# One-hots of the first capsule pass built transposed on ScalarE instead of turned on TensorE

**Trace summary.** One profiled execution on the slowest core, in us unless ns is written; L12 is line 12 of the kernel. 1 busy time (PEld: TensorE's weight loads), 2 busy tenths in 40 slices (PEclk: granted clock), 3 DMA queues, 4 the chain that ended last, 5 costly groups with the idle time before them and its releaser, 6 DMA issues. The chain is left out here.

```text
span 6165.5 us, 123417 instructions
## 1 busy us (share of the span) xinstructions
PE 3928.7 (64%) x27584; PEld 3416.4 (55%) x27585; DVE 3726.5 (60%) x9113; ACT 1637.0 (27%) x4022; POOL 4575.5 (74%) x5214
## 2 busy tenths in 40 slices
PE   1555555455555477777789889946666654666765
PEld 1444445445445365655578878845555553555554
DVE  6333333565665677777877787765555555555555
ACT  1000000111212333333455565531111113222222
POOL 6777777677777677777778878857777775777776
PEclk9766666666666688888899999977777777888887
DMA  4222222222222355555578777732222221222222
GB/s 123 68 70 69 68 69 67 62 69 69 68 69 68 110 173 170 171 169 170 169 240 251 231 216 249 248 106 68 69 68 70 69 68 54 71 71 71 69 71 95
DMA packets 447304, 697.73 MB, mean 113 GB/s; under 512 B 89485, under 2 KB 204570, under 8 KB 446282
## 3 DMA queue, kind: packets, MB, share of 16 engines
q0 software_dynamic: 127616, 263.32, 15.8%
q10 hardware_dynamic: 210816, 255.92, 12.8%
q1 hardware_dynamic: 108746, 177.24, 9.0%
HBM read 506.58 MB, written 189.53 MB: 113 GB/s over the span
## 5 line engine op out<-in xcount | busy, mean ns | idle before, releaser
L758 POOL DMA_INDIRECT u_parts<-table,src x3128 | 2958.6, 946 | 1063.8 <-issue 952.6
L834 PE MATMUL ps_sum<-u_parts,onehot 128*128 x2928 | 657.4, 396 | 693.1 <-SPq L587 554.6
L1370 DVE SCALAR_TENSOR_TENSOR onehot<-dst,minus_row,beside 128x512 f32<-128x512 f32 x1100 | 817.4, 744 | 362.3 <-issue 304.3
L834 PEld LDWEIGHTS ps_sum<-u_parts,onehot 128*128 128x128 f32 x2928 | 576.1, 292 | 777.6 <-issue 777.1
L758 POOL DMA_INDIRECT ring<-table,src x782 | 749.9, 959 | 264.3 <-issue 237.8
L834 PEld LDWEIGHTS ps_sum<-msg,onehot 128*128 128x128 f32 x4896 | 700.7, 215 | 323.3 <-issue 153.6
L834 PE MATMUL ps_u<-u_parts,onehot 128*128 x2928 | 535.3, 343 | 516.4 <-SPq L587 449.6
L834 PE MATMUL ps_sum<-msg,onehot 128*128 128x128 f32 x4896 | 760.1, 304 | 141.7 <-DVE msg L456 98.0
L834 PEld LDWEIGHTS ps_u<-u_parts,onehot 128*128 128x128 f32 x2928 | 473.1, 246 | 566.3 <-issue 565.5
L1663 DVE TENSOR_TENSOR zu<-ps_u,ring 128x512 f32<-128x512 f32 x732 | 503.1, 687 | 350.2 <-SPq L587 196.3
L884 PE MATMUL ps_u<-u_parts,hots 128*128 x5856 | 489.2, 235 | 56.4 <-ACT hots L1140 39.6
(11 more groups left out here) (205 smaller groups left out, 6481.5 us busy)
## 6 DMA issues: line engine op xcount, KB each, us to landing
ring<-z_rows SPq DMA_DIRECT2D x392, 256.0 KB, 3.5
hot_rows<-hots ACTq DMA_DIRECT2D x244, 256.0 KB
hots<-hot_rows ACTq DMA_DIRECT2D x244, 256.0 KB, 3.3
z_rows<-ring SPq DMA_DIRECT2D x196, 256.0 KB, 2.1
u_parts<-table,src POOLq DMA_INDIRECT x3128, 2.5
table<-hots ACTq DMA_DIRECT2D x122, 256.0 KB
wide<-hot_rows ACTq DMA_DIRECT2D x122, 256.0 KB, 3.3
wide_t<-hot_rows ACTq DMA_DIRECT2D x122, 256.0 KB, 3.4
```

What stands on the lines that cost most here:

```text
L758: nc.gpsimd.indirect_dma_start(out=slot(p, c % slots)[:, t * P:(t + 1) * P], out_offset=None, in_=tables[p], in_offset=bass.IndirectOffset ...
L834: last = nc.tensor.matmul(sums[k % len(sums)][:, 0:P], lhsT=(onehot[:, k % HOTS, :, :] if hots_of is None else hots_of)[:, t, :], rhs=rows ...
L1370: V.scalar_tensor_tensor(out=buffers[k % len(buffers)], in0=per_row(dst[:, ds(chunk * TILES, TILES)], [P, TILES, P]), scalar=minus_row0[:, ...
```

**Old kernel.**

- time, median of 3 (lowest to highest): 6168.0 us (6166.79 to 6170.35)
- profiled execution, its own time: 6167.24 us
- its span: 6165.5 us
- POOL busy: 4575.5 us (74%)
- PE busy: 3928.7 us (64%)
- DVE busy: 3726.5 us (60%)
- ACT busy: 1637.0 us (27%)
- gathers of CAPS1, first to last start: 2094.7 to 3081.8 us
- TensorE's mean granted clock: 0.782

**Computes.**

```python
z = xc[src]                      # xc: normalised features, 8 capsules of 16
u = xc
for _ in range(3):
    p = einsum('ecd,ecd->ec', z, u[trg])
    p = softmax(p, axis=1)
    msg = z * p[:, :, None]
    u = segment_sum(msg, trg)
    u = l2norm(u + xc)
```

**Change tried.** The destinations of each chunk come a second time, in another order, from `dst_turned`, one row of 512 for each chunk. For every step of CAPS1 a DMA on ScalarE's queue spreads that row over all 128 partitions. ScalarE makes the transposed one-hot from it with two operations: the square of destination minus node number, then relu(1 - square). The transposes on TensorE and ScalarE's copy out of PSUM are gone, and with them one step of lag: u is formed in the step itself. The two PSUM banks that are free now hold u, which is four deep. The block sums of CAPS1 use the two halves of the two sum banks, four places in all. Messages use four buffers instead of two. TensorE's sum lags five steps instead of three and VectorE's addition eight instead of five; the piecewise normalisation after CAPS1 is placed six steps later.

```diff
+            def spread_chunk(s, k, chunk):
+                act.dma_start(spread[:, k % 2, :], dst_turned_in[ds(chunk, 1), :].partition_broadcast(P))\
+                   .then_inc(spread_in[k % 2], 16)
...
                 if have(0):
                     if not (s.fixed and s + 0 < HOTS):
                         act.wait_ge(hots_saved[k % HOTS], s.in_rounds(16, 0))
+                        act.wait_ge(u_ready, s + (G + 1 - HOTS))
+                    act.wait_ge(spread_in[k % 2], s.in_rounds(32, 16 * (k % 4 // 2) + 16))
+                    turn = hots[:, k % HOTS, 1, :]
+                    nc.scalar.activation(turn, spread[:, k % 2, :], ACT.Square,
+                                         bias=minus_block[:, ds(s + 0, 1)]).then_inc(squared_t, 1)
+                    act.wait_ge(squared_t, s + 1)
+                    if not (s.fixed and s + 2 >= STEPS):
+                        spread_chunk(s, k, chunk(-2))
+                    nc.scalar.activation(turn, turn, ACT.Relu, bias=1.0, scale=-1.0).then_inc(hot_t_ready, 1)
                     act.wait_ge(hot_ready, s + (G + 1))
                     nc.scalar.activation(hots[:, k % HOTS, 0, :],
                                          first_hots[k % LOADED].rearrange("p t f -> p (t f)"),
                                          ACT.Copy).then_inc(hot16_ready, 1)
-                if have(2):
-                    save(s.back(2), k - 2)
                 if have(1):
-                    act.wait_ge(turned, s + G)
-                    nc.scalar.activation(hots[:, (k - 1) % HOTS, 1, :], ps_t[(k - 1) % 2][:, :], ACT.Copy)\
-                      .then_inc(hot_t_ready, 1)
-                if have(2):
-                    act.wait_ge(logit_ready, s + (G - 1))
-                    nc.scalar.activation(prob[:, k % 2, :], logit[:, k % 2, :], ACT.Exp)\
+                    save(s.back(1), k - 1)
+                    act.wait_ge(logit_ready, s + G)
+                    nc.scalar.activation(prob[:, (k - 1) % 2, :], logit[:, (k - 1) % 2, :], ACT.Exp)\
                       .then_inc(prob_ready, 1)
...
                         if p == CAPS1:
-                            pe.wait_ge(hot16_ready, s + (G + 1))
-                            for t in range(TILES):
-                                last = nc.tensor.transpose(ps_t[k % 2][:, t * P:(t + 1) * P],
-                                                           hots[:, k % HOTS, 0, t * P:(t + 1) * P],
-                                                           ident16[:, :])
-                            last.then_inc(turned, 1)
+                            pe.wait_ge(hot_t_ready, s + (G + 1))
...
+        four_us = (ps_u[0], ps_u[1], ps_a, ps_b)
+        u_banks = {CAPS1: four_us, CAPS2: ps_u, CAPS3: ps_u}
+        def pair_place(k):
+            return ps_sum[k // 2 % 2][:, k % 2 * P:(k % 2 + 1) * P]
...
-        SUM_LAG = {CAPS1: 3, CAPS2: 4, CAPS3: 4}
+        SUM_LAG = {CAPS1: 5, CAPS2: 4, CAPS3: 4}
...
-                        if (p - a) * STEPS + (s + 0) == CHUNKS + 7 + (q + 1) * PIECE + d:
+                        if (p - a) * STEPS + (s + 0) == CHUNKS + (13 if n == 1 else 7) + (q + 1) * PIECE + d:
...
-                lag = SUM_LAG[p] + 2 if p == CAPS1 else 3
-                back = 1 if p == CAPS1 else 0
-                near, far = 1 + back, 2 + back
+                lag = SUM_LAG[p] + 3 if p == CAPS1 else 3
+                near, far = 1, 2
...
-                        message(V, two, chunk(far), share_p[two]).then_inc(msg_ready, 1)
+                        dve.wait_ge(step_summed, s + (G + 1 - far - len(messages_at)))
+                        message(V, (k - far) % len(messages_at), chunk(far), share_p[two]).then_inc(msg_ready, 1)
```

More of the change, by code:

```diff
@@ L58, in tiles_before, with build @@
     return uses_before(p, j, GATHERS) * TILES - ends * (TILES - LAST_TILES)
-def build(nc, x_in, src_in, dst_in, dst_rows_in, row_last_in, last_row_in, last_col_in, attr_rows, w1, b1, w2, b2, w_mean, b_mean,
+def build(nc, x_in, src_in, dst_in, dst_turned_in, dst_rows_in, row_last_in, last_row_in, last_col_in, attr_rows, w1, b1, w2, b2, w_mean, b_mean,
           w_edge, b_edge, w_out, b_out, gamma, beta, out):
@@ L116, in build @@
         attr = sb("attr", [TILES * D_EDGE, FAR * P])
+        spread = sb("spread", [P, 2, TILES * P], i32)
         attr_t = sb("attr_t", [P, 2, P])
@@ L125, in build @@
         key_col = sb("key_col", [P, 2])
-        tmp_row = sb("tmp_row", [1, CHUNKS], i32)
+        tmp_row = msg[0:1, 0, 0:CHUNKS].bitcast(i32)
         tmp_col = sb("tmp_col", [P, 2], i32)
-        low_row = sb("low_row", [1, CHUNKS])
+        low_row = msg[0:1, 1, 0:CHUNKS]
         low_col = sb("low_col", [P, 2])
@@ L166, in build @@
         beside = psum("beside", [P, 512])
-        ps_t = [bank[:, :].bitcast(bf16)[:, 0:TILES * P] for bank in (ps_a, ps_b)]
         iota_p = beside[:, 0:P]
@@ L206, in build @@
         tabs_ready = sem("tabs_ready")
+        rows_minus = sem("rows_minus")
         bounds_loaded = sem("bounds_loaded")
@@ L224, in build @@
         share_ready = sem("share_ready")
-        turned = sem("turned")
+        spread_in = [sem(f"spread_in{i}") for i in range(2)]
+        squared_t = sem("squared_t")
         hot_t_ready = sem("hot_t_ready")
@@ L355, in over_steps @@
         def over_steps(eng, engine, body, lag, unroll=UNROLL, fixed=1, reach=None, ends=0, tables=True,
-                       before=None, behind=None, tail=True):
+                       before=None, behind=None, tail=True, onward=0):
             reach = lag if reach is None else reach
@@ L376, in rounds @@
                 old_chunks = values(STEPS - past, past) if old else None
-                chunks = values(s0 - back if back else s0, back + n)
+                more = onward
+                if isinstance(s0, int):
+                    more = min(onward, STEPS - s0 - n)
+                chunks = values(s0 - back if back else s0, back + n + more)
                 for k, s in enumerate(steps_from(eng, s0, n)):
@@ L733, in make @@
                             .to_broadcast([P, 2 * TILES, CAPS]), ALU.mult).then_inc(share_ready, 2)
[L734 to L738, removed]
+                    pool.wait_ge(step_summed, s + (G + 1 - len(messages_at)))
                     pool.wait_ge(share_ready, s + (G + 1))
@@ L826, in multiply_rows, with sum_step @@
                 last.then_inc(row_mm, UNROLL)
-            def sum_step(s, k, p, rows, sums=ps_sum, read=step_added, hots_of=None):
+            def sum_step(s, k, p, rows, sums=ps_sum, read=step_added, hots_of=None, place=None):
                 pe.wait_ge(hot_ready, s + (1 + STEPS * p))
-                if not (s.fixed and s + STEPS * p < len(sums)):
+                if place is not None:
+                    pe.wait_ge(read, s + (STEPS * p - 2 - k % 2))
+                elif not (s.fixed and s + STEPS * p < len(sums)):
                     pe.wait_ge(read, s + (STEPS * p + 1 - len(sums)))
                 for t in range(TILES):
-                    last = nc.tensor.matmul(sums[k % len(sums)][:, 0:P], lhsT=(onehot[:, k % HOTS, :, :] if hots_of is None else hots_of)[:, t, :],
+                    last = nc.tensor.matmul(sums[k % len(sums)][:, 0:P] if place is None else place, lhsT=(onehot[:, k % HOTS, :, :] if hots_of is None else hots_of)[:, t, :],
                                             rhs=rows(t), start=(t == 0), stop=(t == TILES - 1))
@@ L866, in body @@
                         if p == CAPS1:
-                            pe.wait_ge(hot16_ready, s + (G + 1))
-                            for t in range(TILES):
-                                last = nc.tensor.transpose(ps_t[k % 2][:, t * P:(t + 1) * P],
-                                                           hots[:, k % HOTS, 0, t * P:(t + 1) * P],
-                                                           ident16[:, :])
-                            last.then_inc(turned, 1)
+                            pe.wait_ge(hot_t_ready, s + (G + 1))
                         else:
                             pe.wait_ge(hots_loaded[hot_pair(n, k)], hots_there(s, n))
[L875 to L881, removed]
+                        banks = u_banks[p]
+                        if p > CAPS1 or have(len(banks)):
+                            pe.wait_ge(zu_ready, s + (G + 1 - len(banks)))
+                        parts = parts_flat[:, ds(block_of(s, chunk(0)) * (3 * P), 3 * P)]
+                        at = k % HOTS if p == CAPS1 else hot_pair(n, k)
                         for t in range(TILES):
@@ L884, in body @@
                                 last = nc.tensor.matmul(
-                                    ps_u[(k - back) % 2][:, t * P:(t + 1) * P],
+                                    banks[k % len(banks)][:, t * P:(t + 1) * P],
                                     lhsT=hot_pairs[at][:, 1, t * P:(t + 1) * P],
@@ L894, in body @@
                         sum_step(s.back(lag), k - lag, p,
```

(26 more changed lines are left out.)

**Predicted.** The prediction took GpSimd's gathers to bound the changed pass, making its term 0; at the hand-over, 3 to 6 us gained against 2 to 5 us lost gave near -2 us: 6168 - 2 = 6166 us, range 6154 to 6178.

**After the run.** About level: a run takes 0.18% more time than it did.

The changed kernel takes 6178.7 us (median of 39 runs, 6175.7 to 6183.0) against 6168.0 us before (39 runs, 6164.4 to 6170.5): 10.7 us more, a ratio of 1.0018 with a 95% interval of 1.0013 to 1.0022. It is a little slower, clear of noise. The profiled execution's span went from 6165.5 to 6174.6 us, 9.1 us more.

The account below looks back on a forecast made before the run.

Parts of the forecast that it names:

- GpSimd's gathers bound the changed pass, and the work taken from TensorE and given to ScalarE is worth 0 there: CAPS1: 782 gathers of 0.95 us, 0.30 us apart, set the pace; other engines only gain idle time, so 0 us.
- A square and a relu of 0.6 us each: ScalarE in CAPS1: the two new operations, with the other copy and exponential, take about 2.1 us a step, under 4.0.
- The spread rows fall on queues that the gathers do not wait for: CAPS1 DMA: 256 KB of spread destinations a step use queues the gathers' issue does not wait for; 0 us inside the pass.
- One step less ends the drain 3 to 6 us sooner: Hand-over from CAPS1 to CAPS2: one step less from one-hot to message ends the drain some 3 to 6 us sooner.
- Later sums, later loads and the moved normalisation cost 2 to 5 us together: Start of CAPS2: sums two steps later, one-hots loaded behind them, six normalisation steps moved in; about 2 to 5 us lost.
- The strongest way to the slower side, 6183 us: CAPS2's loads wait for later sums, its start slips some 10 us, normalisation adds 5 us; slower had chance 0.12.

**Why the prediction was wrong.**

The forecast was 6166 us, no measurable change, with a range of 6154 to 6178 us. The time is 6178.7 us, 0.7 us outside, and the kernel is slower by 10.7 us or 0.18%, clear of noise.

**The main cause.** CAPS2's first two block sums on TensorE wait for VectorE's last additions of CAPS1, which the change moved from five to eight steps behind. TensorE issues the u that VectorE needs next behind the waiting sum, so the two engines take turns: 5.29 us from the first sum to the second, where the kernel before has 1.64 us. Measured between the same products of z and u on VectorE, four steps at the start of CAPS2 take 16.97 us in place of 9.28: 7.7 us. With nothing but the order of the sum banks turned, so that these two sums need no addition of CAPS1, the kernel was 3.4 us over the one before in place of 10.7, and the four steps took 9.44 us. With the additions seven steps behind in place of eight it took 6170.6 us against 6176.9 us for the changed kernel beside it.

**The second cause.** The normalisation placed six steps later costs 3.2 us over the next 26 steps of the changed kernel. Put into the kernel before alone, it cost 2.9 us by the clock (not clear of noise by itself) and 3.6 us in the same 26 steps of the trace. The likely reason, argued and not shown, is that it runs more in CAPS2, where GpSimd's gathers no longer hide it. With short lags and the normalisation in its old place, everything else changed, the kernel was 1.7 us over the one before (ratio 0.9994 to 1.0012), that is, at parity within the interval.

The two stretches in the traces of all eight measured kernels, one trace each, in us. "In the traces" is the sum of both stretches over that of the kernel before (65.25 us); "measured" is the whole time over the kernel before beside it.

| kernel | four steps | next 26 | in the traces | measured |
|---|---|---|---|---|
| before | 9.28 | 55.97 | | |
| changed | 16.97 | 59.18 | 10.9 | 10.7 |
| changed, measured again | 17.21 | 59.37 | 11.3 | 12.9 |
| changed, banks turned | 9.44 | 59.34 | 3.5 | 3.4 |
| changed, banks turned, normalisation three steps later | 10.87 | 55.70 | 1.3 | 1.6 |
| changed, additions seven steps behind | 11.87 | 59.18 | 5.8 | 6.6 |
| changed, short lags, normalisation back | 9.91 | 55.94 | 0.6 | 1.7 |
| before, normalisation six steps later | 8.84 | 59.57 | 3.2 | 2.9 |

These 30 steps hold the measured difference of every one of them within 1.6 us. The second stretch is 59.2 to 59.6 us in all five with the normalisation six steps later and 55.7 to 56.0 us in the other three. The first is over 11 us only where CAPS2's first sums wait for the late additions.

Step by step:

- *GpSimd's gathers bound the changed pass, and the work taken from TensorE and given to ScalarE is worth 0 there.* Right. POOL started 560 gathers between 2200 and 2900 us before and after, with 0.3 us between them, while PE's busy time fell by 55 us and ACT's rose by 125 us in that stretch. The Trainium skill, in "Perfetto Trace Analysis", section "Optimization Strategy", advises to look at the gaps on the engine that one is optimising for, within the regime at hand, and to find what blocks it there. The trace agrees: POOL's gaps in CAPS1 are 0.3 us each, and none of the removed work stands behind them.
- *A square and a relu of 0.6 us each.* 0.72 and 0.63 us, and 0.54 us between them that was not counted; off the path.
- *The spread rows fall on queues that the gathers do not wait for.* Right: the DMA share rose from 0.53 to 0.77, and the run with short lags, which keeps that traffic, is at parity.
- *One step less ends the drain 3 to 6 us sooner.* This term failed: the drain is as long as it was. From the last gather's start to z times u in CAPS2's third step it is 17.38 us against 17.50 before (17.4 to 20.2 us in all eight traces). The step is 2.3 us earlier in the changed kernel, but the last gather was 2.2 us earlier already. The product at 3092.7 us, which the prediction took for late work of the drain, is the first of CAPS2. CAPS1's last one is this row of the kernel before: `3087.40 0.69 DVE L1663 TENSOR_TENSOR zu<-ps_u,ring 128x512 f32<-128x512 f32 x1 [2.38 <-SPq L587]`. It waited for SyncE's report that its gathered rows had landed (L587); its u was done at 3084.6 us, so a step less on the way to u could not bring it forward.
- *Later sums, later loads and the moved normalisation cost 2 to 5 us together.* This term failed too, and it is the one that makes the loss: the two stretches cost 10.9 us. The normalisation is about 3 us of them, within what was allowed. The longer lags were seen only as a delay of the sums and of the loads behind them. The first u of CAPS2 did wait 3.47 us for its one-hots, but by the third step that delay was made up. What the lags cost lay elsewhere: 7.7 us for TensorE's wait on VectorE's additions, which the sum did not have at all. TensorE's wait on `step_added` stood unchanged beside the diff; what the change moved was the step in which VectorE fulfils it.
- *The strongest way to the slower side, 6183 us,* had the right place, the start of CAPS2, and came within 5 us of the time, but named the loads in place of the additions. With the banks turned the loads are as late (3.68 us of waiting), and the kernel is only 3.4 us over the one before.

The sum in the traces: 2.2 us ahead among the gathers (not shown to come from the change), 0.1 us ahead in the drain, 7.7 us behind for the loop and 3.2 us behind for the normalisation, which makes 8.6 us, and 0.5 us more up to the end of the program, together the 9.1 us between the two spans.

**What to carry to other kernels.**

Here a deeper pipeline in a pass that another engine bounds won nothing inside it, and its lags were paid at the hand-over to the next pass. When a consumer's lag grows, look up every wait on that consumer's semaphore outside the pass, the unchanged ones too, and ask whether the waiting engine issues something behind the wait that the consumer needs first: then the two take turns. In this kernel, giving the next pass's first sums banks that the old pass's sums do not use took back 7.3 us, and one step less of lag took back 6.3 us.

**What the runs showed of the hardware.**

A wait on TensorE was followed by the lower clock. TensorE's windows (length, PE busy, granted clock, DMA share, GB/s) of the changed kernel around the loop:

```profile
3096.00:3104.00 8.00, 3.54 (x40) 0.97 0.93 306
3104.00:3108.00 4.00, 3.02 (x19) 0.50 0.51 162
```

After 4.29 us without a matmul the granted clock was 0.50, 1.2 GHz, and the eight matmuls of a sum took 2.08 us and the twelve of u 1.49 us, where the run with turned banks has 1.11 to 1.16 and 0.83 to 0.98 us. In the kernel before the clock was 1.00 from 3104 to 3115 us. The Trainium skill, in "TensorE: Matmul & The Clock Gate", section "What's actually happening", gives 1.2 GHz as the level of an idle array and 2.4 GHz as that of a busy one; the trace agrees, with 0.50 behind the wait and 1.00 in the kernel before.

In the loop that slow sum and that slow u both lie on the chain. By the durations above they are some 1.6 us of a turn's 5.29 us, an estimate (0.95 us for the sum, 0.66 us for u). The clock alone does not make the loss: the run with short lags had 0.50 from 3098 to 3104 us, with two sums of 2.05 and 2.02 us, and its four steps took 9.91 us. The kernel before had 0.50 from 3096 to 3100 us too, after a wait of 3.74 us.

GpSimd's back-to-back gathers of CAPS1 kept their pace of 1.25 us from start to start, with a mean of 0.96 us each before and after, while the DMA share rose from 0.53 to 0.77.
